# Pairing neighbouring batch rows in a cross-attention kernel, with one load each for a group's positions and values

**Profiler page.** One profiled execution on the slowest core, in us unless ns is written; L12 is line 12 of the kernel. 1 busy time (PEld: TensorE's weight loads), 2 busy tenths in 40 slices (PEclk: granted clock), 3 DMA queues, 4 the chain that ended last, 5 costly groups with the idle time before them and its releaser, 6 DMA issues.

```text
span 220.9 us, 7020 instructions; the slowest of 8 cores (215.6 to 220.9 us)
## 1 busy us (share of the span) xinstructions
PE 193.8 (88%) x2776; PEld 163.5 (74%) x2776; DVE 145.7 (66%) x271; ACT 123.0 (56%) x403; POOL 59.4 (27%) x114
## 2 busy tenths in 40 slices
PE   7669999997998999999889997869599687779990
PEld 6568889865877888888678885658598576657880
DVE  1135677965899899587585997348508989665404
ACT  2136922042648799857243577967406589868500
POOL 2003191000014322222210306322201365554301
PEclk9758999999999999999999999999889979999999
DMA  5999199958885783769986664796484456986200
GB/s 144 178 252 163 51 347 339 174 196 272 277 262 141 183 187 117 235 207 321 299 245 175 177 153 133 204 226 183 110 193 96 120 132 163 185 179 142 51 0 24
DMA packets 66460, 39.95 MB, mean 181 GB/s; under 512 B 36460, under 2 KB 57212, under 8 KB 66428
## 3 DMA queue, kind: packets, MB, share of 16 engines
q1 hardware_dynamic: 66428, 39.51, 67.1%
HBM read 22.19 MB, written 17.30 MB: 179 GB/s over the span
## 4 chain that ended last, share of the span: by engine, by line
PE 60%; DMA 10%; issue 10%; ACT 7%; DVE 6%; POOL 3%; SPq 2%; POOLq 0%; DVEq 0%; ACTq 0%
PE psum L840 13%; PE psum L842 11%; PE psum L841 11%; PE psum L859 6%; PE psum L995 5%; ACT prob L604 5%; PE psum L970 5%; DMA kT<-in_w_q 4%; PE psum L921 4%; PE psum L983 4%; DMA pos_dram<-pos_out 3%; DMA val_in<-val_dram 2%; DMA val_dram<-val_out 2%; ACT probT L585 1%; PE psum L914 1%
## 5 line engine op out<-in xcount | busy, mean ns | idle before, releaser
L604 ACT ACTIVATE prob<-prob,shift 128x128 f32<-128x128 f32 x128 | 49.6, 394 | 5.3 <-POOL shift L528 5.2
L718 DVE TENSOR_SCALAR qT<-psum,u1s 128x512 f32<-128x512 f32 x32 | 34.5, 1122 | 7.6 <-PE psum L842 7.4
L576 ACT ACTIVATE kT<-psum 128x512 f32<-128x512 f32 x32 | 19.1, 596 | 27.2 <-PE psum L842 26.2
L521 POOL TENSOR_TENSOR prob<-prob,weight 128x512 f32<-128x512 f32 x32 | 33.3, 1042 | 2.5
L770 DVE TENSOR_TENSOR prob<-psum,pos_in 128x512 f32<-128x512 f32 x32 | 22.0, 688 | 13.7 <-PE psum L970 8.6
L995 PE MATMUL psum<-probT,val_in 128*64 128x64 f32 x512 | 22.6, 232 | 8.2 <-issue 5.1
L516 POOL TENSOR_TENSOR weight<-inverse,mask_i 128x4 f32<-128x4 f32 x32 | 6.4, 201 | 77.5 <-DVE inverse L787 77.3
L995 PEld LDWEIGHTS psum<-probT,val_in 128*64 128x64 f32 x512 | 18.2, 141 | 11.2 <-issue 5.5
L585 ACT ACTIVATE probT<-psum 128x512 f32<-128x512 f32 x32 | 19.0, 593 | 13.1 <-PE psum L983 13.0
L701 DVE TENSOR_TENSOR pos_out<-psum,u2r 128x320 f32<-128x320 f32 (+3 forms) x32 | 18.9, 591 | 10.8 <-PE psum L842 5.0
L970 PEld LDWEIGHTS psum<-kT,qT 64*64 64x64 f32 x1024 | 18.3, 136 | 9.1 <-issue 5.4
(11 more groups left out here) (90 smaller groups left out, 355.7 us busy)
## 6 DMA issues: line engine op xcount, KB each, us to landing
pos_dram<-pos_out SPq DMA_DIRECT2D x32, 256.0 KB, 2.9
val_dram<-val_out SPq DMA_DIRECT2D x32, 256.0 KB, 3.9
pos_in<-pos_dram SPq DMA_DIRECT2D x64, 128.0 KB, 3.9
val_in<-val_dram SPq DMA_DIRECT2D x64, 128.0 KB, 3.8
h_tok<-in_h SPq DMA_DIRECT2D x2, 512.0 KB, 7.3
mlp<-in_mlp_w SPq DMA_DIRECT2D x2, 512.0 KB, 15.3
x_tok<-in_x SPq DMA_DIRECT2D x2, 256.0 KB, 3.8
att<-in_w_r SPq DMA_DIRECT2D x1, 512.0 KB, 6.1
```

Of the source, the lines that this page charges most:

```text
L521: nc.gpsimd.tensor_tensor(p, p, weight[:, g % 4, :].unsqueeze(2).to_broadcast([128, GP, TOT]), ALU.mult).then_inc(prob_done, 1)
L604: last_exp = nc.scalar.activation(e, e, ACT.Exp, bias=shift[:, g % 4, p:p + 1], scale=EXP_SCALE, accum_out=total[:, g % 4, p:p + 1])
L718: last = nc.vector.tensor_scalar(query_cols(g, c), ps.rearrange("k (q s b) -> k q s b", q=2, s=XR), SHRINK, u1s[:, n + 1:n + 2], ALU.mult, ...
```

**Starting point.**

- time, median of 3 runs: 223.17 us (222.55 to 223.79)
- time of the profiled execution: 222.65 us
- its span on the slowest core: 220.9 us (cores 215.6 to 220.9)
- TensorE busy: 193.8 us (88% of the span)
- VectorE, ScalarE, GpSimd busy: 145.7, 123.0, 59.4 us
- chain that ended last: PE 60%, DMA 10%, issue 10%, ACT 7%, DVE 6%
- DMA queue of the kernel: 66428 packets, 39.51 MB, 67.1% of 16 engines
- TensorE waits before L995 under "issue": 5.1 us in 3 waits, longest 2.3 us
- VectorE waits for `pos_in` (L770): 4.8 us in 4 waits
- TensorE waits for `val_in` by name: 0.8 us in 1 wait

**Reference program.**

```python
h = jnp.concatenate([mem, x], axis=1)
q = (x @ w_q).reshape(b, nh, seg_len, d)
k = (h @ w_k).reshape(b, nh, total, d)
v = (h @ w_v).reshape(b, nh, total, d)
r = (R[-total:] @ w_r).reshape(1, nh, total, d)
ac = jnp.einsum('bhid,bhjd->bhij', q + u1, k)
bd = jnp.einsum('bhid,bhjd->bhij', q + u2, r)
bd = bd[:, :, i_idx, shift_idx]
s = jnp.where(causal, ac + bd, 0.0) / d ** 0.5
s = jnp.where(s == 0.0, -jnp.inf, s)
p = jax.nn.softmax(s, axis=-1) * att_mask[:, None, :, None]
att = (p @ v).reshape(b, seg_len, nh * d)
y = att @ mlp_w + x
mu = jnp.mean(y, axis=-1, keepdims=True)
var = jnp.mean((y - mu) ** 2, axis=-1, keepdims=True)
return (y - mu) / jnp.sqrt(var + 1e-05) * ln_gamma + ln_beta
```

**Modification.** A pair is now made of batch rows `2p` and `2p+1` instead of `p` and `p+64`. Eight batch rows of a group are then neighbours in DRAM. The positions of a group are read with one DMA over 128 partitions (each of 256 KB), and the values with one DMA too; the tile of the values has the batch row as its middle index. The waits on the loads count 16 for a group where they counted 32. The views of keys, queries, mask and model rows follow the new pairing.

```diff
--- before.py
+++ after.py
@@ -212,7 +212,7 @@
         pos_out = [sb(f"pos_out{k}", [128, BANK]) for k in range(4)]
         val_out = [sb(f"val_out{k}", [128, BANK]) for k in range(VAL_OUT)]
         pos_in = [sb(f"pos_in{k}", [128, GP * TOT]) for k in range(4)]
-        val_in = [sb(f"val_in{k}", [128, 2, GP, D]) for k in range(4)]
+        val_in = [sb(f"val_in{k}", [128, GP * 2, D]) for k in range(4)]
 
         prob = [sb(f"prob{k}", [128, GP * TOT]) for k in range(4)]
         probT = [sb(f"probT{k}", [128, GP, 128]) for k in range(2)]
@@ -292,7 +292,7 @@
 
         def pair_keys(g, e, z, p):
 
-            b = HP * z + p
+            b = 2 * p + z
             return kT[g][HALF * e:HALF * (e + 1), HALF * b:HALF * (b + 1)]
 
         def key_cols(g, c):
@@ -363,8 +363,8 @@
 
         def model_rows(array, n, h, z):
 
-            b = HALF * z + HP * h
-            return array[b:b + HP, n * XR:(n + 1) * XR, :]
+            first = 2 * HP * h
+            return array[first:first + 2 * HP, n * XR:(n + 1) * XR, :].rearrange("(p z) s m -> z p s m", z=2)[z]
 
         def pos_width(s):
 
@@ -419,20 +419,15 @@
 
 
                 wait_from(sp, scores_added, n * GROUPS + (g - 3))
-                for half in range(2):
-                    b = HALF * half + GP * g
-                    src = pos_dram[bass.ds(n, 1), b:b + GP, :].rearrange("o p (i j) -> (o i) p j", j=TOT)
-                    dst = pos_in[g % 4][HALF * half:HALF * (half + 1), :].rearrange("i (p j) -> i p j", j=TOT)
-                    sp.dma_start(dst, src).then_inc(pos_loaded[g % 4], 16)
+                src = pos_dram[bass.ds(n, 1), 2 * GP * g:2 * GP * (g + 1), :].rearrange("o (p z) (i j) -> (o z i) p j", z=2, j=TOT)
+                sp.dma_start(pos_in[g % 4][:, :].rearrange("i (p j) -> i p j", j=TOT), src).then_inc(pos_loaded[g % 4], 16)
 
             def load_val(n, g):
 
 
                 wait_from(sp, values_done, n * GROUPS + (g - 3))
-                for half in range(2):
-                    b = HALF * half + GP * g
-                    src = val_dram[bass.ds(n, 1), b:b + GP, :].rearrange("o p (j d) -> (o j) p d", d=D)
-                    sp.dma_start(val_in[g % 4][:, half, :, :], src).then_inc(val_loaded[g % 4], 16)
+                src = val_dram[bass.ds(n, 1), 2 * GP * g:2 * GP * (g + 1), :].rearrange("o b (j d) -> (o j) b d", d=D)
+                sp.dma_start(val_in[g % 4][:, :, :], src).then_inc(val_loaded[g % 4], 16)
 
             def store_rows(n, h):
 
@@ -644,7 +639,7 @@
             nc.scalar.activation(u1s[:, :], psum[:, 2, 16:16 + NH], ACT.Copy, scale=SHRINK)
             for half in range(2):
                 last = nc.scalar.activation(mask_i[HALF * half:HALF * (half + 1), :],
-                                            psum[0:SEG, 2, 32 + HALF * half:32 + HALF * (half + 1)], ACT.Copy)
+                                            psum[0:SEG, 2, 32:160].rearrange("i (p z) -> i z p", z=2)[:, half, :], ACT.Copy)
             last.then_inc(small_copied, 1)
             block_program(-1, range(SETUP + 1, SETUP + 2))
             for k in range(2):
@@ -764,7 +759,7 @@
 
 
                 dve.wait_ge(scores_done, n * GROUPS + (g + 1))
-                dve.wait_ge(pos_loaded[g % 4], n * 128 + 32 * (g // 4 + 1))
+                dve.wait_ge(pos_loaded[g % 4], n * 64 + 16 * (g // 4 + 1))
 
                 wait_from(dve, transposed, n * GROUPS + (g - 3))
                 nc.vector.tensor_tensor(by_half(s), score_banks.rearrange("k e (r c) -> k e r c", c=NC), by_half(pos_in[g % 4][:, :]),
@@ -943,18 +938,18 @@
                             copied(max(TOKENS, key=order.index))
 
                             pe.wait_ge(wk_split, 1)
-                        last = product(ps.rearrange("k (t z p) -> k t z p", t=HR, z=2),
+                        last = product(ps.rearrange("k (t b) -> k t b", t=HR),
                                        [part[:, c * 128:(c + 1) * 128] for part in (wk_hi, wk_lo)],
-                                       [part[:, :].rearrange("m (t z p) -> m t z p", t=HR, z=2)[:, :, :, HP * g:HP * (g + 1)]
+                                       [part[:, :].rearrange("m (t b) -> m t b", t=HR)[:, :, 2 * HP * g:2 * HP * (g + 1)]
                                         for part in h_parts])
                     if kind == "query":
                         g, c = what
 
                         pe.wait_ge(wq_split, 2)
                         for q in range(2):
-                            last = product(ps[:, 256 * q:256 * (q + 1)].rearrange("k (s z p) -> k s z p", s=XR, z=2),
+                            last = product(ps[:, 256 * q:256 * (q + 1)].rearrange("k (s b) -> k s b", s=XR),
                                            [part[:, (2 * c + q) * 128:(2 * c + q + 1) * 128] for part in (wq_hi, wq_lo)],
-                                           [part[:, :].rearrange("m (s z p) -> m s z p", s=XR, z=2)[:, :, :, HP * g:HP * (g + 1)]
+                                           [part[:, :].rearrange("m (s b) -> m s b", s=XR)[:, :, 2 * HP * g:2 * HP * (g + 1)]
                                             for part in x_parts])
                     last.then_inc(job_done, 1)
 
@@ -988,12 +983,12 @@
 
 
                 pe.wait_ge(probT_done, n * GROUPS + (g + 1))
-                pe.wait_ge(val_loaded[g % 4], n * 128 + 32 * (g // 4 + 1))
+                pe.wait_ge(val_loaded[g % 4], n * 64 + 16 * (g // 4 + 1))
                 wait_from(pe, att_done, bank_used(n, g))
                 for k in range(GP):
                     for z in range(2):
                         last_mm = nc.tensor.matmul(values_bank(n, g)[HALF * z:HALF * (z + 1), SEG * k:SEG * (k + 1)],
-                                                   val_in[g % 4][:, z, k, :], probT[g % 2][:, k, SEG * z:SEG * (z + 1)],
+                                                   val_in[g % 4][:, 2 * k + z, :], probT[g % 2][:, k, SEG * z:SEG * (z + 1)],
                                                    start=True, stop=True)
                 last_mm.then_inc(values_done, 1)
```

**Forecast.** The prediction took TensorE to bound most of the kernel, with waits for values from 134 to 160 us. It took 3.5 us there and 0.5 us at first loads off 223.2 us: 219.2 us, range 215.8 to 222.4 us.

**Effect.** New time over old: 0.9707, so faster.

| | before | after |
|---|---|---|
| time, median | 222.87 us (222.55 to 223.79, 4 runs) | 217.84 us (215.57 to 220.16, 4 runs) |
| ratio | 1 | 0.9707, 95% interval 0.9653 to 0.9762 |
| span of the slowest core in the profiled execution | 220.9 us | 214.4 us |

A forecast was written before the change was run, and what follows sets the result against it.

The forecast's parts named there:

- Which engine bounds the kernel, and where it waits: From 134 to 160 us TensorE, busy 19.51 of 26 us, waits for values because SyncE issues without a pause.
- What a large issue costs: SyncE's loads: a large one issues as fast as a small one, saving 36.1 us, about 1.13 us per group.
- The three waits of 5.1 us: Between 134 and 160 us TensorE waits for values whose loads are late; 3.5 of 5.1 us expected back.
- The sum of 4.0 us: Whole kernel: 3.5 us from the late waits plus 0.5 us at the first loads, 223.2 to 219.2 us.
- the first loads of both heads: At the first loads of either head: 0.5 us more expected back.
- the rest of the idle time: TensorE's other idle time hangs on ScalarE and VectorE and stays, so no gain from it.
- The other side: All 32 groups: 256 KB load issues twice as long, lands a microsecond later; 0.1 us lost each, 226.4 us; slower 0.06.
- the rival: The slower case in both heads: large loads land a microsecond later than two halves, giving 226.4 us; chance of slower 0.06.

**Why the prediction was right, and where it was too small.**

The main cause of the measured gain of 6.5 us (ratio 0.9707, 0.9653 to 0.9762) is that SyncE gets sooner to each load and to the stores behind it. On the mean of the cores TensorE's waits for the values of groups 14 to 16 (of 32 groups of batch rows, 16 for each head) fell from 2.50 to 0.41 us. The cause shows in both directions. With the old pairing and split loads, but the second halves of 26 loads issued by ScalarE beside SyncE, the kernel took 220.13 us, ratio 0.983 (0.975 to 0.991); most of these halves also went out earlier than before and through a queue of ScalarE's own, but a pair took no less time to land (7.0 us from its first issue, 5.0 us before). With the changed kernel's single transfers, but two tiny DMAs issued ahead of each, it took 225.62 us, ratio 1.015 (1.007 to 1.022), slower than the kernel before. The pairing alone, with split loads, took 224.1 us beside 223.0, and none of its executions was below 221.4: it is the condition for the single DMA and not the gain.

**Which engine bounds the kernel, and where it waits: right, but for SyncE in the end of the stretch.** The prediction said that TensorE bounds most of the kernel, and that it waits for values between 134 and 160 us because SyncE issues there without a pause. The waits were for values: the product at 146.37 us started 0.09 us after the second half of its load had landed. SyncE had no pause up to 148.26 us, but then stood still until 152.41 us, which the prediction did not see. After the change TensorE was busy for 23.11 of these 26 us instead of 19.51 on the same core, with the DMA share up from 0.64 to 0.85.

**What a large issue costs: right.** The prediction took it that a load of 256 KB issues as fast as one of 128 KB. It took 592 and 522 ns (median, positions and values) where the half had taken 617 and 511. With the rarer long issues counted, the loads' time on SyncE fell from 85.1 to 46.6 us, mean of the cores; the prediction had 36.1 us less. It also said that the packets stay as many, and they were 65404 instead of 66428.

**The three waits of 5.1 us, of which 3.5 us were to come back: right in size, half right in its reason.** 1.5 us were left, so 3.6 us came back. The first two waits were loads issued late. The third, 2.35 us, had another gate: the first load of the second head's values waits until the last store of values has landed, and that store stood behind the loads in SyncE's queue. Before, it went out 1.78 us after its copy had ended, after the change 0.46 us. When ScalarE issued the value stores itself, in the old kernel with all its split loads, the last one went out after 0.39 us and TensorE did not wait for the values of groups 14 to 16 on any core, where it had waited 2.50 us in the mean before. That kernel as a whole gained nothing (ratio 0.9989). ScalarE's own copies came later, so that TensorE waited for them instead (0.6 to 1.0 us ahead of the values product of group 14, on every core), and the first values product of the second head began 14.05 us after VectorE's add for group 17, against 15.73 before and 12.99 with the change. It was 1.2 us slower from group 12 to 17, where ScalarE had stores to issue, and 1.2 us slower at 70 to 76 us, where it is the same as the kernel before.

**The sum of 4.0 us: too small, by two terms.** One was left out: what a wait does to TensorE's clock. Before, TensorE stood idle for 2.35 us ahead of 128 output products, was granted 0.80 of its clock in the 5 us that followed, and took 5.04 us for them. After the change it had not stood idle, had the full 2.4 GHz, and took 3.65 us: 1.4 us more on that core. In the same kernel the first head's 128 output products, at 113 us, had taken 3.72 us. Three of the eight cores lost clock there, so the term is about 0.5 us in the mean (1.4 us times three eighths). The same happened at the other end of the kernel: on another core TensorE waited 2.68 us for the first values, and was granted 0.57 of its clock from 74 to 78 us; after the change that core did not wait and had 1.00. (That idle time lowers the clock is read from these traces, and no run isolates it; an idle time of that length does not always do it, as one core of the kernel with only the values merged stood idle for 2.93 us and did the 128 products at full speed.) The other was mis-sized: the prediction gave 0.5 us to the first loads of both heads and held the rest of the idle time to be fixed. Told by VectorE's adds of positions, one for each of the 32 groups (0 to 15 are the first head), the gain up to group 17 was 2.1 us, mean of the cores: 1.0 us where the first values arrive (add 4 to add 5, 5.55 to 4.55 us; TensorE's wait for them fell from 0.99 to 0.36 us), 0.1 us after that, 0.4 us where the position terms are stored (add 10 to 12; VectorE's waits for these stores fell from 3.1 to 2.4 us), 0.6 us up to add 17. From add 17 to 21 it was 3.4 us (26.07 to 22.69). The core of the page, on which the prediction was read, had next to nothing of this up to add 11; the core with the wait of 2.68 us had 4.1 us at the first place (8.4 to 4.2 us), of which the wait is one part and the clock behind it another. It was a page of one core taken for eight.

**The other side, a large load that lands later: it hardly did.** On the core of the page a load landed in a median of 5.3 us (values) and 5.7 us (positions) from the start of its issue, where one half had taken 3.8 and 3.9. But a group needs both halves, and the second started about 0.65 us later and took its turn behind the first. From the start of the first issue to the last landing, median over all cores, a group's positions took 5.0 us before and 5.2 us after, and its values 5.0 us both times. On the core of the page it was 4.8 and 5.7 us (positions), 5.1 and 5.3 us (values). So the microsecond that the rival counts on is there for the positions of one core and not for the eight. Nor did the issue take twice as long.

**What SyncE's total busy time does not explain.** With two tiny DMAs behind each single load SyncE was busy for 91.4 us, longer than in the kernel before (85.1 us), and the ratio was still 0.990 (0.983 to 0.996). With the same two ahead it was 89.1 us and 1.015. So it is not the sum that counts but what stands ahead of a transfer. With the tiny ones behind, the last value store was issued 2.37 us after its copy and the load that waits for it went out only 3.77 us later, where it had been 5.25 us: part of the delay was taken up by faster transfers. The loads landed faster too, in a median of 3.9 us (positions) and 3.8 us (values) over all cores, against 5.2 and 5.0 us in the changed kernel. That the DMA engines had less in hand there fits, and was not isolated.

**Left open.** How large the gain at the first values is. From add 4 to 5 most kernels with positions in one load took 4.5 to 4.9 us (with small issues ahead of them 7.2), those with positions in halves 5.4 to 6.8, which is a clear order; but the kernel with the value stores on ScalarE is the kernel before up to 87 us and took 6.77 us there where that took 5.55, so one execution of each says little about the size. The kernel with only the values merged gained in the late stretch (23.2 us from add 17 to 21 instead of 26.1) and lost a microsecond from add 10 to 12, where VectorE waited 4.1 us for stores of position terms to land, against 3.1 before; its ratio was 0.996 (0.991 to 1.0005). The pairing alone waited 4.2 us there. Both read the positions in halves out of the new pairing; why their stores land later was not shown.

The page "DMA: Bandwidth & Descriptors" of the Trainium skill says, under "Rules for kernel authors", that spreading DMAs over several issuing engines brings no bandwidth and saves only the sequencer's issue time. By that rule moving 26 of the 128 loads to ScalarE pays only where issue time is what is short, and the run agrees: it gained 1.7% in a kernel whose SyncE issued without a pause up to 148 us. The same section advises one transfer over 128 partitions instead of two over disjoint halves, since the halves share the same engines. Of the two kinds of load only the positions were split like that. The trace agrees: both halves together had landed 5.0 us after the first issue started and the single load 5.2 us, so the halves won nothing as transfers, and what they cost was their second issue.

**What to carry to other kernels.**

Where one engine issues all DMAs in program order, read its timeline: if it has no pause, every load counts with its issue (here 0.5 to 0.6 us, for 128 as for 256 KB), and the stores behind it are late as well. Lay data out so that one DMA fetches what is needed together, or give part of the issues to another engine, if that engine has time: with 26 second halves issued by ScalarE it paid here (0.983), while value stores moved to ScalarE freed the values and held up ScalarE's copies instead (0.999). And put what the chain needs next at the head of the queue. Read more than one core before sizing such a gain, and allow for what TensorE's clock can lose behind a wait (here 1.4 us behind 2.35 us, on three cores of eight).

**What was not expected of the hardware.**

- The issue of a load became cheaper when other DMAs stood between the large ones: 431 ns (positions) and 393 ns (values) in the median, with a small issue behind each, against 592 and 522 ns without, while a DMA of 32 pieces of 8 bytes took 611 ns. The size of a transfer does not set the cost of its issue.
- A wait of 2.35 us of TensorE was followed by 5 us at a granted clock of 0.80, which cost more than half as much again (1.4 us). On other cores and kernels idle times of 1.57, 2.18 and 2.93 us at the same place were followed by 128 products at full speed.
- Loads landed sooner when SyncE issued them with other small DMAs between them: 256 KB in a median of 3.9 and 3.8 us with two small DMAs behind each, against 5.2 and 5.0 us without (all cores).
- The issue of a single DMA can take up to 2.8 us (position load, changed kernel) or 3.1 us (before), beside a median of 0.6 us.
